# Message collecting in a graph layer: six of nineteen tiles split, their one-hots made by ScalarE

## The diff under test

`CX` goes from 4 to 6: the first half of a bucket has 4 plain and 6 split tiles. The exact one-hots are no longer made by one comparison on VectorE. ScalarE makes them: it adds 128 to a line of node numbers of its own (`marks`), takes |node of the row - marks| for each of the six tiles, and then Relu(1 - that) for all six together, which is 1 where the two are equal and 0 elsewhere. TensorE waits for a semaphore of its own (`exact_ready`) before the split tiles. Some semaphores of other stages are merged into two counting ones (`iotas`, `filled`), with the counts of their waits raised; those parts of the diff are mostly left out here.

```diff
--- before
+++ after
@@ -59,7 +59,7 @@
 CROWS = CAPR * RUN
 CJ = CROWS // P
 CA = 10
-CX = 4
+CX = 6
 NO_SOURCE = 127 * P
 FAR = float(1 << 20)
 SCALE = 2048.0
...
@@ -81,6 +81,13 @@
 XN_AT = 4
 
 
+SEND_SLOTS = 4
+IOTAS_SORT = 9
+IOTAS_GATE = IOTAS_SORT + 3
+FILLS_SORT = 2
+FILLS_SEND = FILLS_SORT + 1 + SEND_SLOTS
+
+
 def ds(start, size):
     return bass.ds(start, size)
...
@@ -140,6 +147,8 @@
         self.starts = m.sb("starts", [1, NB], I32)
 
         self.steps = m.sem("steps")
+        self.iotas = m.sem("iotas")
+        self.filled = m.sem("filled")
         self.pe_turn = m.sem("pe_turn")
         self.act_turn = m.sem("act_turn")
         self.dve_turn = m.sem("dve_turn")
...
@@ -905,7 +914,7 @@
                 pool.memset(zeros[:], 0.0).then_inc(zero_set, 1)
                 for s in range(SLOTS):
                     pool.memset(msg[:, s, :, :, ROW_W + 1:ROW], 0.0).then_inc(pads_set, 1)
-                pool.wait_ge(pads_set, SLOTS)
+                pool.wait_ge(pads_set, FILLS_SORT + 1 + SLOTS)
 
                 def group(i, s, turn):
                     pool.wait_ge(meta_ready, i + 1)
...
@@ -1157,6 +1166,10 @@
 
         hot = m.sb("hot", [P, 2 * (CA - CX) + CJ - CA, P])
         nodes = m.sb("nodes", [P, P])
+        marks = m.sb("marks", [P, P])
+        apart = m.sb("apart", [P, CX, P])
+        step = m.sb("step", [P, 1])
+        one = m.sb("one", [P, 1])
         own = m.sb("own", [P, 2, D])
         sums = m.sb("sums", [P, 2, D])
         src_col = m.sb("src_col", [P, GT], I32)
...
@@ -1173,6 +1186,10 @@
         hot_ready = m.sem("hot_ready")
         high_ready = m.sem("high_ready")
         rest_ready = m.sem("rest_ready")
+        marks_set = m.sem("marks_set")
+        marks_ready = m.sem("marks_ready")
+        apart_ready = m.sem("apart_ready")
+        exact_ready = m.sem("exact_ready")
         added = m.sem("added")
         sums_ready = m.sem("sums_ready")
         turned = m.sem("turned")
...
@@ -1312,6 +1329,9 @@
                 general = dve.value_load(c.flag[0:1, 0:1], min_val=0, max_val=1)
                 steps = Steps(dve, steps_sem)
                 dve.memset(hid[:, LAST, :, (NBK - LAST * CH) * P:CN], 0.0)
+                dve.memset(step[:], float(P))
+                dve.memset(one[:], 1.0)
+                dve.tensor_scalar(marks[:], c.line[:], float(-P), None, ALU.add).then_inc(marks_set, 1)
                 steps.link(dve.tensor_scalar(nodes[:], c.line[:], float(-P), None, ALU.add))
 
                 def finish(b, s, uses):
...
@@ -1336,10 +1356,6 @@
                         if later(b, 2 - h):
                             dve.wait_ge(added, 2 * (b - 2 + h) + h + 1)
                         dve.sem_inc(dve_turn, 1)
-                        if h == 0:
-                            wide = [P, CX, P]
-                            dve.tensor_tensor(exact[:, s], nodes[:].unsqueeze(1).to_broadcast(wide),
-                                              rows[:, u, 0:CX, ROW_ID].unsqueeze(2).to_broadcast(wide), ALU.is_equal)
                         for j in range(max(j0, CX), j1):
                             ins = dve.tensor_scalar(hot_of(s, j), nodes[:], node_of(u, j),
                                                     weight_of(u, j), ALU.is_equal, ALU.mult)
...
@@ -1410,6 +1426,7 @@
                                             start=(j == CX), stop=(j == CJ - 1))
                         if h == 0:
                             pe.wait_ge(high_ready, b + 1)
+                            pe.wait_ge(exact_ready, b + 1)
                             pe.sem_inc(pe_turn, 1)
                             for j in range(CX):
                                 pe.matmul(ps_sum[:, s, 0:D], exact[:, s, j, :], high[:, s, j, :], start=False, stop=False)
...
@@ -1454,6 +1471,15 @@
                     for j in range(CX):
                         ins = act.activation(high[:, s, j, :], features(u, j), ACT.Copy, scale=weight_of(u, j))
                     ins.then_inc(high_ready, 1)
+                    act.activation(marks[:], marks[:], ACT.Identity, bias=step[:, 0:1]).then_inc(marks_ready, 1)
+                    act.wait_ge(marks_ready, b + 1)
+                    act.sem_inc(act_turn, 1)
+                    for j in range(CX):
+                        ins = act.activation(apart[:, j, :], marks[:], ACT.Abs, scale=-1.0, bias=node_of(u, j))
+                    ins.then_inc(apart_ready, 1)
+                    act.wait_ge(apart_ready, b + 1)
+                    act.sem_inc(act_turn, 1)
+                    act.activation(exact[:, s], apart[:], ACT.Relu, scale=-1.0, bias=one[:, 0:1]).then_inc(exact_ready, 1)
                     if later(b, 1):
                         keep(b - 1, *((i, u - 1) if u else (i - 1, CH - 1)))
...
@@ -1470,6 +1496,7 @@
                 with act.If(general):
                     buckets_in_turn(act, slow_bucket)
                 with act.Else():
+                    act.wait_ge(marks_set, 1)
                     all_buckets(act, bucket)
                     keep(NBK - 1, LAST, (NBK - 1) % CH)
```

More of the change, by code:

```diff
@@ L301, in sort_edges @@
         eps_sem = m.sem("eps_in")
-        pads_set = m.sem("pads_set")
+        pads_set = c.filled
         slot_set = m.sem("slot_set")
-        iotas = m.sem("iotas")
+        iotas = c.iotas
         consts = m.sem("consts")
@@ L822, in send_messages @@
 def send_messages(nc, c, k, plain, messages):
-    SLOTS = 4
+    SLOTS = SEND_SLOTS
     with ExitStack() as ctx:
@@ L860, in send_messages @@
         sent = [m.sem(f"sent{s}") for s in range(SLOTS)]
-        zero_set = m.sem("zero_set")
+        zero_set = c.filled
         zero_out = m.sem("zero_out")
-        pads_set = m.sem("pads_set")
+        pads_set = c.filled
         steps_sem = c.steps
@@ L893, in group @@
                     sp.dma_start(window[:, s, :], plain[ds(base, P), :]).then_inc(window_in[s], 16)
-                sp.wait_ge(zero_set, 1)
+                sp.wait_ge(zero_set, FILLS_SORT + 1)
                 end = sp.value_load(c.starts[0:1, NBK:NB], min_val=0, max_val=MAXRUNS * RUN)
@@ L1947, in _ @@
                 dve.memset(pay[:, :, :, PAY_TOKEN:PAY], 0.0)
-                dve.wait_ge(iotas, 3)
+                dve.wait_ge(iotas, IOTAS_SORT + 3)
                 steps.link(dve.tensor_copy(sign[:], sign_i[:]))
@@ L2236, in experts @@
         w_in = m.sem("w_in")
-        iotas = m.sem("iotas")
-        none_set = m.sem("none_set")
-        none_clear = m.sem("none_clear")
+        iotas = c.iotas
+        none_set = c.filled
+        none_clear = c.filled
         none_out = m.sem("none_out")
@@ L2284, in _ @@
             def _(sp):
-                sp.wait_ge(none_set, 1)
+                sp.wait_ge(none_set, FILLS_SEND + 2)
                 for e in range(NE):
@@ L2313, in _ @@
                 pool.memset(none[:], 0.0).then_inc(none_clear, 1)
-                pool.wait_ge(none_clear, 1)
+                pool.wait_ge(none_clear, FILLS_SEND + 1)
                 pool.memset(none[:, PAY_TOKEN:PAY_TOKEN + 1], float(NO_TOKEN)).then_inc(none_set, 1)
@@ L2371, in along @@
                     return numbers[:].unsqueeze(1).to_broadcast(shape)
-                dve.wait_ge(iotas, 4)
+                dve.wait_ge(iotas, IOTAS_GATE + 4)
                 steps.link(dve.tensor_copy(sign[:], sign_i[:]))
```

## What the kernel has to compute

```python
x = x + gnn(layernorm(x), src, dst, edge_weight, ...)
# in gnn:
msgs = edge_vals[:, None] * x[edge_col]
agg = jax.ops.segment_sum(msgs, edge_row, num_segments=n)
h = (1.0 + eps[0]) * x + agg
h = bn_relu(h @ W1 + b1, g1, be1)
h = bn_relu(h @ W2 + b2, g2, be2)
# then x = x + ffn(layernorm(x)): gelu(x @ W1 + b1), a softmax gate, the one expert that it picks
```

## Where the time went without the edit

| | |
|---|---|
| median of 3 runs | 3293.78 us (3293.01 to 3302.79) |
| the profiled execution's own time | 3287.31 us |
| its span | 3285.5 us |
| mean granted TensorE clock | 0.954 of full speed |
| busy share of the span | PE 87%, PEld 73%, DVE 74%, ACT 50%, POOL 23% |
| plain matmuls of collecting (line 1409) | 657.5 us busy, 2940 instructions |
| their one-hots on VectorE (line 1344) | 393.6 us, 1470 |
| high parts on ScalarE (line 1455) | 166.5 us, 392 |
| rest parts on VectorE (line 1351) | 163.5 us, 392 |

### Profiler output for the unedited kernel

How to read it: one execution, slowest core, us unless ns; L and a number is a source line. 1 busy time by engine, 2 the same in 40 slices (tenths; PEclk the granted TensorE clock), 3 DMA queues, 4 the chain that set the end, 5 groups by cost and what they waited for, 6 DMA issues and landing times. The chain is left out here.

```text
span 3285.5 us, 70238 instructions
## 1 busy us (share of the span) xinstructions
PE 2855.5 (87%) x20200; PEld 2391.4 (73%) x20201; DVE 2423.1 (74%) x5978; ACT 1633.4 (50%) x3211; POOL 746.1 (23%) x733
## 2 busy tenths in 40 slices
PE   4676768888888886999999999987999999599998
PEld 2333357777777875888888888765777777399998
DVE  8888877777777775888888888766666666666665
ACT  3664246666666664222222222575777777633332
POOL 1000026555555553000000000021222222122222
PEclk9888889999999998999999999998999999799999
DMA  2332047777777777999899999200344444566664
GB/s 55 106 113 74 1 144 295 301 286 296 289 294 287 292 296 273 339 337 333 329 331 338 334 340 340 75 0 20 124 167 175 155 171 157 217 187 212 211 215 143
DMA packets 214807, 710.53 MB, mean 216 GB/s; under 512 B 28495, under 2 KB 104313, under 8 KB 189514
## 3 DMA queue, kind: packets, MB, share of 16 engines
q1 hardware_dynamic: 130778, 405.55, 36.2%
q0 software_dynamic: 83952, 304.02, 23.8%
HBM read 383.91 MB, written 340.05 MB: 220 GB/s over the span
## 5 line engine op out<-in xcount | busy, mean ns | idle before, releaser
L1409 PE MATMUL coll_ps_sum<-coll_rows,coll_hot 128*128 128x256 f32 x2940 | 657.5, 381 | 26.4 <-DVE coll_hot L1344 26.3
L1060 PE MATMUL send_ps_msg<-send_parts,send_pick 128*128 128x256 f32 x3584 | 551.1, 298 | 111.6 <-ACT send_msg L1100 103.7
L1409 PEld LDWEIGHTS coll_ps_sum<-coll_rows,coll_hot 128*128 128x128 f32 x2940 | 552.1, 191 | 102.2 <-DVE coll_hot L1344 29.2
L1100 ACT ACTIVATE send_msg<-send_ps_msg 128x1024 f32<-128x1024 f32 x448 | 454.7, 1028 | 225.6 <-PE send_ps_msg L1060 191.5
L1060 PEld LDWEIGHTS send_ps_msg<-send_parts,send_pick 128*128 128x128 f32 x3584 | 468.5, 195 | 133.8 <-issue 65.2
L915 POOL DMA_INDIRECT messages<-send_msg,send_to x448 | 477.1, 1065 | 362.0 <-ACT send_msg L1100 206.1
L963 DVE TENSOR_SCALAR send_pick<-send_ps_local,edges_down 128x512 fp32r<-128x512 f32 x448 | 334.5, 747 | 200.0 <-PE send_ps_local L1048 172.0
L1344 DVE TENSOR_SCALAR coll_hot<-coll_nodes,coll_rows 128x128 f32<-128x128 f32 x1470 | 393.6, 341 | 4.4 <-issue 2.5
L1463 ACT ACTIVATE nodes_hid<-coll_ps_turned 128x256 f32 (+1 forms) x98 | 37.6, 384 | 552.9 <-PE coll_ps_turned L1241 552.9
L2005 DVE TENSOR_TENSOR gate_act_lo<-gate_act_h,gate_act_hi 128x512 fp32r<-128x512 f32 x200 | 141.4, 707 | 167.6 <-ACT gate_act_hi L1914 149.4
L2462 PE MATMUL exp_ps_y<-exp_w_hi,exp_hT_hi 128*128 x840 | 244.8, 291 | 7.6 <-DVE exp_hT_lo L2416 7.6
(11 more groups left out here) (324 smaller groups left out, 5795.9 us busy)
## 6 DMA issues: line engine op xcount, KB each, us to landing
coll_rows<-messages SPq DMA_DIRECT2D x98, 1300.0 KB, 7.3
coll_rows<-messages SPq DMA_DIRECT2D x98, 1170.0 KB, 7.3
exp_pay<-regions SPq DMA_DIRECT2D x105, 646.0 KB
send_window<-node_rows SPq DMA_DIRECT2D x112, 128.0 KB
node_rows<-sort_xn SPq DMA_DIRECT2D x25, 512.0 KB, 5.1
coll_own<-node_rows SPq DMA_DIRECT2D x98, 128.0 KB, 4.0
sort_xt<-in_x_dram SPq DMA_DIRECT2D x24, 512.0 KB, 4.4
layers_w<-in_x_dram SPq DMA_DIRECT2D x24, 384.0 KB
```

Source lines behind the costliest of these rows:

```text
L1060: ins = pe.matmul(ps_msg[:, q % 2, a, :], pick[:, q * RUN + a, :], parts[:, s % 2, part, :], start=(part == 0), stop=(part == 1))
L1100: act.activation(msg[:, s, q, :, 0:D], ps_msg[:, q % 2, :, :], ACT.Copy).then_inc(kept, 1)
L1409: ins = pe.matmul(ps_sum[:, s, 0:D], hot_of(s, j), features(u, j), start=(j == CX), stop=(j == CJ - 1))
```

## Forecast, written ahead of the run

The prediction took the ordered chain between transposes of sums in collecting as binding, 8.95 us a bucket against 7.89. So (8.95 - 7.89) x 97 = 103 us more, 3397 us, range 3360 to 3435.

## Timing with the edit

Run time went up by 2.7%.

The kernel became slower: 3387.34 us (3379.16 to 3395.49), where eight runs of the kernel before have a median of 3297.38 us. The ratio is 1.0273, 95% interval 1.0258 to 1.0287: about 90 us more.

A forecast was written before the change was run, and what follows sets the result against it.

The forecast's parts named there:

- TensorE saves 0.3 us a bucket: Collecting, TensorE: 15 plain tiles become 13; plain costs two matmuls of 0.22 us, split 0.29 us; two tiles save 0.3 us.
- The ring grows by 1.6 us to 8.95 us: Collecting, ordered chain transpose to next transpose: two more high and rest parts add 1.6 us to 7.20, about 8.95 us.
- VectorE's dropped comparison lies outside the ring: Collecting, VectorE: it loses its comparison, which lies outside the ordered chain of about 8.95 us.
- A second loop: Collecting: ScalarE's six high parts, marks, Abs and Relu, then TensorE's split tiles; 7.9 to 9.1 us, near but not binding.
- the first loop: Collecting: the ordered chain from one transpose of sums to the next, about 8.95 us, taken as binding.
- Transfers have more room: Collecting, transfers: with the longer period they have more room and do not bind; no size given.
- The other side: Collecting: chains a bucket ahead, TensorE alone binds, 7.65 to 7.35 us; about 50 us back, 3244 us; chance faster 0.03.

## Afterwards

### Why the prediction was right

It forecast 3397 us (3360 to 3435); the kernel took 3387 us, 2.7% more than before (ratio 1.0273, 1.0258 to 1.0287).

**Main cause.** Two more split tiles lengthen a ring that passes through three engines in program order: transpose of one bucket's sums (TensorE), keep (the copy of the turned sums) and the next bucket's high parts (ScalarE), rest parts, nine one-hots and sums (VectorE), next transpose. Before, the ring closed in about 7.2 us, under the 7.65 us that TensorE needed for a bucket. With six tiles the ring sets the pace: 8.87 us a bucket where it had been 7.89, over 97 periods 95 us. Three measurements show it. With six split tiles but the one-hots back on VectorE the kernel was still 2.4% slower (8.85 us a bucket). With four split tiles and the one-hots left on ScalarE nothing was lost (ratio 0.997, 7.90 us). With six tiles and the same instructions, only the keep moved one bucket later so that the ring opens, the loss shrank from 2.7% to 0.7% (8.15 us).

**Step by step.**

- *TensorE saves 0.3 us a bucket.* It does: with six split tiles and the keep one bucket later, a bucket in which it waited for nothing took 1718.78 - 1711.46 = 7.32 us, 7.65 before. In the changed kernel the saving became waiting: for the exact one-hots (0.81 us in one bucket) and for the sums (0.37 us in the same).
- *The ring grows by 1.6 us to 8.95 us.* It grew to 8.87 on average, 8.89 in one bucket of its timeline. High parts went from 1.69 to 2.49 us, rest parts from 1.67 to 2.46, as priced. The small excess of the forecast is in the step from sums to transpose, put at 0.12 us and seen as 1751.88 - (1751.36 + 0.47) = 0.05.
- *VectorE's dropped comparison lies outside the ring.* Right. It took 0.69 us before, but at a time when VectorE would wait for the high parts anyway. In the changed kernel that wait is 177.0 us in 80 buckets, 2.2 each, and with the comparison put back (0.96 us for 768 columns) it was 104.2 us in 80, 1.3 each: the offloaded work had been filling idle time.
- *A second loop, over ScalarE's one-hots, of 7.9 to 9.1 us, not binding.* Not binding is right, but it stood only about half a microsecond behind, inside a forecast interval that reached above the ring's own 8.95 us: taking the first loop as binding was a choice and not a result of the sum. With three of VectorE's plain one-hots left out the period fell from 8.87 to 8.31 us, not to 8.07, and there TensorE waited only for the exact one-hots. Priced in the trace: marks 0.39 us (put at 0.3), six Abs 1.86 (1.5 to 2.4), Relu 0.94 (0.9 to 1.2).
- *Transfers have more room.* Right: their share of the stretch fell from 0.92 to 0.80.
- *The other side: if the chains ran a bucket ahead, TensorE alone would bind at 7.35 us, 50 us under before.* The mechanism is real, the size was wrong. Its sum sets TensorE's 7.35 us, from single buckets, against the stage's mean of 7.89 us, which already held 0.24 us beyond TensorE's 7.65. Like against like it is 0.3 x 97 = 29 us. With the keep and the loads of own rows moved one bucket later the kernel was 0.9934 (0.9912 to 0.9956) of the kernel before, about 22 us faster, at 7.78 us a bucket. What keeps it above 7.32 us is not settled; the longest of the waits points to the arrival of rows, for which ScalarE waited 119 us in a stretch of 710 us. The transfers then ran at 341 GB/s (336 in the kernel before); that this rate is the limit is not shown.

The Trainium skill, "Perfetto Trace Analysis", section "Optimizing Scalar/DVE Operations", says that moving work to ScalarE may make sense when VectorE is saturated. The trace agrees with the condition in it: with six split tiles VectorE was busy 525 of 730 us and waited for ScalarE inside each bucket, so it was not saturated, and moving its comparison bought nothing (8.87 against 8.85 us).

### What to carry to other kernels

Before splitting work among engines, follow one item of a loop through all of them in program order and add up how long it takes to come back to its start; that sum is a floor beside the busiest engine's own time, and the longer of the two sets the pace. While the ring is the longer, work that is moved off an engine helps only if it was in that ring. Where the ring binds, look first for a step (here a copy of finished sums) that stands between two items without need: moving it one item later brought back 0.72 us of 0.98, with no instruction changed. When a ring is opened, look next at when the input arrives, for its requests may be tied to the same ring: here a load that waited for sums stood in the queue ahead of the rows, and moving it took the period from 8.15 to 7.78 us.

### What the runs showed of the hardware

- On ScalarE one wide operation is cheaper than several narrow ones over the same columns. An Abs of 128 columns took 389 ns, a Relu of 768 columns 935 ns, and six Abs in a row 1.86 us, so 0.29 us for each after the first: twice as long for 768 columns as the one Relu.

The Trainium skill, "ScalarE: Activation LUTs", section "What ACT_TABLE_LOAD costs", gives 280 ns + 0.833 ns per column for an activation whose bias is a column of values, with 93 ns of overlap between neighbours. An estimate from it is 387 ns for 128 columns and 920 ns for 768; the trace agrees (389 and 935), and also in the overlap.

- Abs and Relu among Copy and Identity cost no table load in collecting: the changed kernel's trace has four loads of 1283 ns over the whole span, as has the one before, and none belongs to a line of collecting. The Trainium skill, "ScalarE: Activation LUTs", section "Table sets: the hidden batching unit", says that the cheap functions are in every set; this trace agrees.
- Over collecting (1320 to 2050 us) the loads moved at most 341 GB/s in these runs, with the DMA engines' share at 0.93. That is not their ceiling: for the 12 us from 1308 to 1320 us, in the run with the comparison back on VectorE, they moved 422 GB/s at a share of 1.02. Whether the 336 GB/s and 0.92 of the kernel before held it back, no run here shows.
